# Moving the shared expert's splits, the logit transposes and the last store in a float32 mixture-of-experts kernel

**Profiler page.** The page is one execution under the profiler, slowest core; times in us unless marked ns, Lnnn a source line. Parts: engine busy times, 40 slices in busy tenths (PEclk is TensorE's granted clock), DMA queues, the critical chain, the costliest instruction groups (busy, mean ns, idle before and its releaser), DMA issues.

```text
span 286.2 us, 4459 instructions
## 1 busy us (share of the span) xinstructions
PE 280.4 (98%) x1264; PEld 232.4 (81%) x1264; DVE 167.9 (59%) x261; ACT 112.4 (39%) x219; POOL 108.8 (38%) x75
## 2 busy tenths in 40 slices
PE   7999999999999999999999999999999999999995
PEld 7788888788888888888888888888888888888883
DVE  1778555866555456665545566655545666555553
ACT  2768542444443223444432234444322344443230
POOL 2000494443443344433424444334334443343340
PEclk9999999999999999999999999999999999999999
DMA  4621589543244444433244444423444443432204
GB/s 119 217 77 59 165 281 228 135 127 103 84 101 101 126 128 128 128 96 111 68 119 119 128 128 127 113 88 94 107 111 128 128 128 97 115 98 56 73 0 147
DMA packets 17696, 33.55 MB, mean 117 GB/s; under 512 B 2746, under 2 KB 8378, under 8 KB 17692
## 3 DMA queue, kind: packets, MB, share of 16 engines
q1 hardware_dynamic: 17644, 33.37, 41.9%
q0 software_dynamic: 48, 0.13, 0.2%
HBM read 32.18 MB, written 1.31 MB: 117 GB/s over the span
## 4 chain that ended last, share of the span: by engine, by line
PE 94%; DMA 2%; DVE 1%; issue 1%; ACT 0%; DVEq 0%; ACTq 0%; POOLq 0%
PE gate_ps L649 10%; PE acc L651 10%; PE gate_ps L651 10%; PE acc L649 10%; PE gate_ps L650 10%; PE acc L650 10%; PE up_ps L649 10%; PE up_ps L651 10%; PE up_ps L650 10%; PE acc L661 1%; DMA gathered<-in_cond_w,table_row 1%; DMA itok_sb<-in_itok 1%; PE acc L735 0%; PE acc L734 0%; PE acc L687 0%
## 5 line engine op out<-in xcount | busy, mean ns | idle before, releaser
L313 POOL TENSOR_TENSOR inter<-inter,route_bc 128x512 f32<-128x512 f32 x64 | 103.9, 1625 | 163.3 <-DVE inter L511 132.1
L517 DVE TENSOR_TENSOR inter_lo<-inter,inter_hi 128x512 fp32r<-128x512 f32 x64 | 74.5, 1167 | 0.2 <-ACT inter_hi L366 0.2
L352 ACT ACTIVATE dp_hi<-dp_raw 128x256 fp32r<-128x256 f32 x32 | 13.3, 419 | 150.8 <-PE acc L651 150.8
L502 DVE TENSOR_TENSOR dp_lo<-dp_raw,dp_hi 128x256 fp32r<-128x256 f32 x32 | 14.9, 468 | 92.2 <-ACT dp_hi L352 92.2
L649 PE MATMUL gate_ps<-h_hi,gu_hi 128*128 128x512 f32 x128 | 50.1, 391 | 0.2 <-DVE gu_lo L496 0.2
L511 DVE TENSOR_TENSOR inter<-silu_sb,up_ps 128x512 f32<-128x512 f32 x64 | 44.0, 687 | 10.6 <-ACT silu_sb L359 5.3
L649 PE MATMUL up_ps<-h_hi,gu_hi 128*128 128x512 f32 x128 | 49.9, 390 | 0.0
L650 PE MATMUL gate_ps<-h_lo,gu_hi 128*128 128x512 f32 x128 | 49.8, 389 | 0.0
L651 PE MATMUL gate_ps<-h_hi,gu_lo 128*128 128x512 f32 x128 | 49.8, 389 | 0.0
L651 PE MATMUL up_ps<-h_hi,gu_lo 128*128 128x512 f32 x128 | 49.8, 389 | 0.0
L650 PE MATMUL up_ps<-h_lo,gu_hi 128*128 128x512 f32 x128 | 49.8, 389 | 0.0
(11 more groups left out here) (79 smaller groups left out, 199.8 us busy)
## 6 DMA issues: line engine op xcount, KB each, us to landing
route_bc<-routing_dram SPq DMA_DIRECT2D x60, 256.0 KB, 3.8
gu_raw<-in_gu_w SPq DMA_DIRECT2D x32, 256.0 KB, 3.9
dp_raw<-in_dp_w SPq DMA_DIRECT2D x32, 128.0 KB, 2.0
x_sb<-in_x SPq DMA_DIRECT2D x2, 512.0 KB, 3.4
route_bc<-routing_dram SPq DMA_DIRECT2D x8, 128.0 KB, 2.9
xt_sb<-in_x_t SPq DMA_DIRECT2D x1, 1024.0 KB, 8.2
out_t<-out_sb SPq DMA_DIRECT2D x3, 256.0 KB, 2.1
routing_dram<-route_t SPq DMA_DIRECT2D x2, 130.0 KB
```

The costliest lines, as they stand in the source:

```text
L313: pool.tensor_tensor(inter[:, j, :], inter[:, j, :], route_bc[:, s, half * HALF:(half + 1) * HALF], ALU.mult).then_inc(weighted, 1)
L352: act.activation(dp_hi[:, s, :], dp_raw[:, s, :], ACT.Copy).then_inc(dp_hi_ready, 1)
L502: dve.tensor_tensor(dp_lo[:, s, :], dp_raw[:, s, :], dp_hi[:, s, :].bitcast(f32), ALU.subtract).then_inc(dp_ready, 1)
L517: dve.tensor_tensor(inter_lo[:, j, :], inter[:, j, :], inter_hi[:, j, :].bitcast(f32), ALU.subtract).then_inc(inter_ready, 1)
```

**Starting point.**

| quantity | value |
|---|---|
| median of 3 runs (lowest to highest) | 287.41 us (287.40 to 287.59) |
| profiled execution, its own time | 287.74 us |
| span of the profiled execution | 286.2 us |
| busy: PE, DVE, ACT, POOL | 280.4, 167.9, 112.4, 108.8 us |
| share of PE in the chain that ended last | 94% |
| all of PE's waits that the profile lists | 1.7, 0.6 and 0.2 us, the last two on the diagonal blocks and the first low part |
| one shared split on ACT, on DVE; the last of them starts at | 0.62, 0.68 us; 51.5 us |
| first use of the shared splits on PE | 275.5 us |

**Reference program.**

```python
logits = x @ gate_w.T
topv, topi = jax.lax.top_k(logits, TOP_K)
rw = jax.nn.softmax(topv.astype(jnp.float32), axis=-1)
W = jnp.zeros((N, E), x.dtype).at[jnp.arange(N)[:, None], topi].set(rw)
gu = jnp.einsum('nh,eih->nei', x, gu_w)
gate, up = (gu[..., :I], gu[..., I:])
inter_w = silu(gate) * up * W[:, :, None]
out = jnp.einsum('nei,ehi->nh', inter_w, dp_w)
sh_inter = silu(x @ sh_gate_w.T) * (x @ sh_up_w.T)
out = out + sigmoid(x @ sh_gate1_w.T) * (sh_inter @ sh_down_w.T)
```

**Change tried.** The shared expert's splits go from behind iteration 1 to the first two slots of the last iteration, on ACT and on DVE. The logit transposes of the first half go behind the first gate product, ahead of those of the second half. The last of the five stores is issued by ACT instead of SP.

```diff
--- before.py
+++ after.py
@@ -282,7 +282,7 @@
             refill_dp(last, 0)
             refill_route(last, 1)
 
-            for n, (half, k, cols) in enumerate(PIECES):
+            for n, (half, k, cols) in enumerate(PIECES[:-1]):
                 sp.wait_ge(out_ready, n + 1)
                 sp.dma_start(out_t[k * 128:k * 128 + 128, cols], out_sb[:, k, cols]).then_inc(stored, 16)
             sp.wait_ge(stored, 16 * len(PIECES))
@@ -447,15 +447,19 @@
             inter_split(0, 0, True)
             for j in range(SLOTS):
                 slot(1, j, first=True)
-            for half in range(2):
-                shared_inter_split(half)
             with act.Fori(2, PAIRS // 2 - 1) as i:
                 for j in range(SLOTS):
                     slot(i, j)
             for j in range(SLOTS):
                 slot(PAIRS // 2 - 1, j, end=True)
+                if j < 2:
+                    shared_inter_split(j)
             for j in range(SLOTS - LAG, SLOTS):
                 inter_split(PAIRS // 2 - 1, j, False)
+
+            half, k, cols = PIECES[-1]
+            act.wait_ge(out_ready, len(PIECES))
+            act.dma_start(out_t[k * 128:k * 128 + 128, cols], out_sb[:, k, cols]).then_inc(stored, 16)
 
 
         @block.vector
@@ -767,9 +771,9 @@
             pe.wait_ge(rw_ready, 1)
             logits(0)
             logits(1)
-            logits_transpose(0)
             pe.wait_ge(gu_ready, 1)
             product(0, 0, 0, gate_ps, gate_done)
+            logits_transpose(0)
             logits_transpose(1)
             product(0, 0, 1, up_ps, up_done)
             gate_up(0, 1, True)
```

**After the run.** The edit hardly moved the run time (+0.41%).

The changed kernel takes 288.71 us (median of 5, 288.55 to 288.91) where the kernel before takes 287.41 us (median of 5, 287.33 to 287.93): a ratio of 1.0041, 95% interval 1.0030 to 1.0051. It is slower by about 1.3 us.

A forecast was written before the change was run, and what follows sets the result against it. The prediction took PE, busy for 98% of the span, to bound the kernel. It summed 287.41 + 1.3 (stall at the third gate product) - 0.1 to about 288.6 us, with a range of 288.0 to 289.0.

The forecast's parts named there:

- PE bounds the kernel, so that an early stall arrives at the end in full: Whole kernel: PE is busy for 98% of the span, so whatever makes it wait early arrives at the end in full.
- The transposes come 1.38 us later: Prologue on PE: the first half's logit transposes, put behind the first gate product, come 1.38 us later.
- No link between them and the first gating has slack: Router chain through DVE and ACT: without slack, the first gating moves from 20.63 to about 22.0 us, ending about 22.72.
- PE loses 1.3 us at the third gate product: Prologue on PE: the product waits for its bank and starts at about 22.75 instead of 21.46 us, losing 1.3 us.
- the 0.11 us that were taken for slack: Before the change, PE's third gate product starts at 21.46 us, only 0.11 us after the first gating's end at 21.35.
- The saved switch between transposes and products: Prologue on PE: one switch fewer saves about 0.1 us, which disappears in the wait at the third gate product.
- The shared expert's splits waited for nobody in iteration 1: Splits of 0.62 us on ACT and 0.68 us on DVE, moved to the last iteration: no effect.
- The fifth store on another queue gains 0 to 0.1 us: End of the kernel: the fifth store hardly queued behind the fourth's issue on SP, so another queue gains 0 to 0.1 us.

**Why the prediction was right in its main step, and where it missed.**

The measured loss of 1.3 us (287.41 to 288.71 us) comes from one cause: the first half's logit transposes, put behind the first gate product, delay the router, the router delays the first silu and the first gating, and PE's third gate product, which waits for the bank that this gating frees, starts 1.42 us later, with 0.96 us listed as a wait for it. With the transposes moved alone the kernel took 288.81 us beside 287.72 for the kernel before on that chip (ratio 1.0040); with the splits alone (287.41 us) or the store alone (287.81 us) no difference is shown. With everything changed, but PE's third gate product waiting for the silu instead of the gating, it took 287.93 us, 0.8 less than the changed kernel's 288.71 us, though the router was as late as with the transposes moved alone. The rest of the loss is that the silu is late too: there the product still starts 0.66 us later than before.

- *PE bounds the kernel, so that an early stall arrives at the end in full.* Right. PE has no wait after the prologue in any of the four kernels of the experiments nor in the changed one. The kernel before has one in its profiled execution, see the fifth point; so of the 1.42 us there, only 0.96 show at the last matmul.
- *The transposes come 1.38 us later.* Right but for 0.04 us: they start at 16.52 instead of 15.00 us, 1.42 us later after the same 0.10 us as below, and the product in front of them takes 1.40 us (15.12 to 16.52 us).
- *No link between them and the first gating has slack.* Right: the chain of waits runs from the transposes through DVE's maxima, ACT's exponentials, ACT's load of the function table (1.28 us) and the silu to the gating, with 0.03 us or less between the links. The Trainium skill, "ScalarE: Activation LUTs", section "What ACT_TABLE_LOAD costs", has 1283 ns for the load and a drain of about 1380 ns beside it. This trace agrees on the load (1.28 us) and not on the sum: the exponentials end at 20.20 us and the silu starts at 21.51.
- *PE loses 1.3 us at the third gate product.* Somewhat small: 1.42 us, after 0.10 us by which the whole execution was behind at the first logit product. The forecast let PE start 0.03 us after the gating; the trace has 0.14 us there, a handshake between DVE's end and PE's start. Before, the gating ended at 21.32 and the product began at 21.46, so the product stood already at its limit, and the 0.11 us that were taken for slack were this handshake. With the splits or the store alone changed it began 0.16 and 0.17 us after the gating, so the slack is 0.03 us at most. The route transposes in front of the product are late as well (21.36 against 21.11 us), a second path that the forecast did not have; the wait for the gating hides it. The saved switch between transposes and products vanished in the wait, as forecast.
- *The shared expert's splits waited for nobody in iteration 1.* This step failed. In the profiled execution of before they held back a low part for which PE waited, together with another low part on DVE that took 0.94 instead of 0.43 us, and 0.44 us were lost in front of iteration 2; the wait stood in the profile and was put at another low part. The traces tie it to the moment at which a routing row lands: with only the store changed, the row landed 0.5 us earlier, POOL's multiplies ended before they slowed DVE, and the gap was gone with the splits still in place, as it was with only the transposes moved. What moves the landing stays open. The splits moved alone gave 287.41 beside 287.72 us, ratio 0.9992 with an interval of 0.9976 to 1.0007, so a gain in the median is possible and not shown. It can't make up all the spread of the kernel before (287.27 to 289.35 us): with the splits moved, single runs still came to 288.32 us.
- *The fifth store on another queue gains 0 to 0.1 us.* In keeping with the runs, in part by luck. The store's issue does end 0.10 us sooner, but the span's end comes 0.36 us earlier in all and 0.29 us are added outside the span, two larger terms that the forecast did not have and that nearly cancel. With the store alone the kernel took 287.81 beside 287.72 us (interval of the ratio 0.9987 to 1.0019). Some 0.27 us of the shorter end lie behind the store's last landing; why was not isolated.

The predicted 288.6 us was 0.11 us low; the stall was undercounted by 0.12 us (1.42 against 1.3): 0.04 us at the transposes, 0.08 us at the slack that was none.

**What to carry to other kernels.**

When work is moved behind other work on the engine that is never idle, follow its consumers through every engine until they come back to that engine, and compare that moment with the one at which it needs them, with the handshake counted in: a product that shows no wait may start within 0.03 us of its limit. Where a wait guards two buffers, split it, since the one that is free first (here the gate bank, by the silu) may carry the engine over part of a late chain: that gave back about 0.8 of 1.4 us here. A difference between two single traces of 0.4 us may belong to the moment at which a transfer landed: here it was gone too in kernels that left the suspected part in place, and changing that part alone showed no difference in the median.

**What the runs showed of the hardware.**

With the one transfer on ACT's queue the span behind the last matmul's start was 3.35 us instead of 3.71, but the part of the time outside the span was 1.82 us instead of 1.54, on average over the 29 runs of the three kernels that had it. A span alone would have shown a gain of 0.36 us, most of which the time doesn't have.

DVE's subtraction of two operands slows down while POOL multiplies. The 128x256 one took 0.94 us in the profile before, where POOL's multiplies had 0.66 us to go, and 0.43 us with the store alone changed, where they had 0.06. The 128x512 one, alone 0.68 us, took 1.78 in the profile before:

```profile
53.11 1.58 POOL L313 TENSOR_TENSOR inter<-inter,route_bc 128x512 f32<-128x512 f32 x1 [2.48 <-DVE inter L511]
...
53.46 1.78 DVE L517 TENSOR_TENSOR inter_lo<-inter,inter_hi 128x512 fp32r<-128x512 f32 x1
```

The Trainium skill, "SBUF — State Buffer", section "Who interferes with whom", says that a DVE operation with two SBUF inputs and a GpSimd operation that reads SBUF can't use the port pair that they share at the same time, and that the later one waits. These lines agree: the two slow subtractions began while POOL's multiply ran and ended 0.28 and 0.55 us after its end, so most of their own 0.43 and 0.68 us lies behind it.
